# Two-layer graph kernel: first stage in chunks of 128 partitions, selection matrices six visits ahead, middle-stage biases added by VectorE

**Trace summary.** The page is one execution under the profiler, slowest core; times in us unless marked ns, Lnnn a source line. Parts: engine busy times, 40 slices in busy tenths (PEclk is TensorE's granted clock), DMA queues, the critical chain, the costliest instruction groups (busy, mean ns, idle before and its releaser), DMA issues. The chain is left out here.

```text
span 4693.9 us, 69009 instructions
## 1 busy us (share of the span) xinstructions
PE 3124.0 (67%) x9972; PEld 1992.0 (42%) x9972; DVE 2477.5 (53%) x8664; ACT 1816.0 (39%) x5309; POOL 3278.0 (70%) x3457
## 2 busy tenths in 40 slices
PE   1067777777777777777756777676777776767750
PEld 1035445445444544544433444444444444444420
DVE  4355555555555555555534444454545454544458
ACT  2201111111111111111115666666666665666656
POOL 3077777777777777777627777777777777777755
PEclk9578888888888888888767777777777777777775
DMA  4444444444444444444414444444444444444439
GB/s 152 152 118 129 131 131 128 130 132 128 128 131 126 123 127 128 125 128 128 113 48 109 109 108 109 109 109 109 108 109 109 110 109 109 109 109 109 109 104 272
DMA packets 355838, 570.97 MB, mean 122 GB/s; under 512 B 149739, under 2 KB 243556, under 8 KB 355496
## 3 DMA queue, kind: packets, MB, share of 16 engines
q0 software_dynamic: 163392, 438.99, 34.8%
q1 hardware_dynamic: 129194, 63.22, 5.1%
q10 hardware_dynamic: 62942, 66.14, 4.2%
HBM read 512.35 MB, written 57.31 MB: 121 GB/s over the span
## 5 line engine op out<-in xcount | busy, mean ns | idle before, releaser
L740 POOL DMA_INDIRECT ring<-table,idx_st x3320 | 3144.2, 947 | 1294.3 <-issue 1256.0
L940 PE MATMUL bank<-ring,onehot 128*128 128x257 f32 x3320 | 1184.7, 484 | 627.4 <-DVE onehot L1031 587.3
L1200 PE MATMUL bank<-ring,onehot 128*128 128x257 f32 x3320 | 1302.3, 529 | 193.7 <-ACT onehot L1256 193.3
L940 PEld LDWEIGHTS bank<-ring,onehot 128*128 128x128 f32 x3320 | 690.9, 231 | 1001.5 <-DVE onehot L1031 801.4
L1364 DVE SCALAR_TENSOR_TENSOR acc<-acc,fcol,bank 128x257 f32 x1660 | 800.2, 482 | 568.1 <-PE bank L1200 456.6
L1021 DVE TENSOR_TENSOR acc<-acc,bank 128x257 f32 x1660 | 701.9, 423 | 704.3 <-PE bank L940 568.8
L1256 ACT ACTIVATE onehot<-work,wcol,nwcol 128x128 f32<-128x128 f32 x1660 | 801.7, 483 | 550.2 <-DVE acc L1364 528.1
L1200 PEld LDWEIGHTS bank<-ring,onehot 128*128 128x128 f32 x3320 | 756.8, 254 | 523.1 <-ACT onehot L1256 338.5
L1249 ACT ACTIVATE work<-iota,loc_st 128x128 f32<-128x128 f32 x1660 | 634.2, 388 | 14.7 <-ACT nwcol L1240 0.2
L1031 DVE TENSOR_SCALAR onehot<-iota,loc_st 128x128 f32<-128x128 f32 x1660 | 480.6, 303 | 0.6 <-DVE acc L1056 0.6
L1169 PE MATMUL bank<-ident,ring 128*17 128x128 f32 x98 | 37.1, 378 | 438.4 <-DMA ring<-table,idx_st 438.4
(11 more groups left out here) (247 smaller groups left out, 2289.5 us busy)
## 6 DMA issues: line engine op xcount, KB each, us to landing
ring<-table,idx_st POOLq DMA_INDIRECT x3320
table<-work ACTq DMA_DIRECT2D x98, 129.0 KB
mid<-work ACTq DMA_DIRECT2D x98, 128.0 KB, 2.6
ring<-table SPq DMA_DIRECT2D x14, 896.0 KB
ring<-mid SPq DMA_DIRECT2D x14, 896.0 KB, 7.5
ring<-in_x SPq DMA_DIRECT2D x20, 625.0 KB
table<-ring ACTq DMA_DIRECT2D x20, 625.0 KB
work<-table ACTq DMA_DIRECT2D x97, 128.0 KB
```

What stands on the lines that cost most here:

```text
L740: pool.indirect_dma_start(rows[:, k, i * RW:i * RW + width], None, table, bass.IndirectOffsetOnAxis(idx_st[k][:, i:i + 1], 0)).then_inc(s_ ...
L940: nc.tensor.matmul(psum[VB[(k + i) % VIS]][:, 0:ACW], onehot[(k + i) % 4][:, :], rows[:, k, i * RW:i * RW + ACW], start=True, stop=True).t ...
L1200: nc.tensor.matmul(psum[VB[(k + i) % VIS]][:, 0:ACW], onehot[(k + i) % 4][:, :], rows[:, k, i * RW:i * RW + ACW], start=True, stop=True).t ...
```

**Old kernel.**

| what | value |
|---|---|
| median of the timed runs | 4684.68 us |
| the profiled execution's own time, and its span | 4695.75 us, 4693.9 us |
| TensorE clock granted, mean | 0.783 |
| PE, DVE, ACT, POOL busy | 67%, 53%, 39%, 70% |
| setup | 0 to about 220 us |
| first gather stage with drain and tail | about 220 to 2433 us |
| second gather stage and its drain | about 2433 to 4600 us |
| last stage | about 4600 to 4694 us |

**Computes.**

```python
h = relu(layernorm(x))
seg = segment_sum(h[src], dst); cnt = segment_sum(1, dst)
x = x + concat(h, seg / max(cnt, 1)) @ W_left + b_left + h @ W_right
h = relu(layernorm(x))
z = h @ W.T + b                                    # second layer
hh = z / norm(z) * sigmoid(h @ mag_w.T + mag_b) * 1.5
scores = hh[src] @ a_s + hh[dst] @ a_t
w = segment_softmax(scores, dst)
y = hh + segment_sum(hh[src] * w, dst)
x = x + clip_norm(tanh(norm(y)) * y / norm(y), 0.95)
```

**Patch.** The first stage reads 14 chunks of 128 partitions times 7 rows (the last overlaps the one before it), in a new order among the index steps. In the first gather stage the selection matrices have eight buffers and are built six visits ahead, across group borders, and the loop of visits has `n` turns instead of `n + 2`. The biases `b0` and `b1` are no longer TensorE products with a row of ones: VectorE adds them from copies on all partitions, `b0` to `xb` and `b1` while it copies the second layer's product from PSUM to a new buffer `zb`. The middle steps have other places among the visits, and ScalarE's `deviation_a` comes ahead of `rows_b`.

```diff
-    CP, CK = 125, 5
-    CR = N // CP
-    CHUNKS = CR // CK
+    CK = 7
+    CHUNKS = -(-N // (P * CK))
+    def chunk_row(c):
+        return min(c * P * CK, N - P * CK)
...
-        x_chunks = x.rearrange("(p r) c -> p r c", p=CP)
-        h_chunks = table0.rearrange("(p r) c -> p r c", p=CP)
+        def chunk_of(table, c):
+            return table[chunk_row(c):chunk_row(c) + P * CK, :].rearrange("(p j) c -> p j c", j=CK)
...
-                sp.dma_start(xbuf[c % XB], x_chunks[:, c * CK:(c + 1) * CK, :]).then_inc(s_xl[c % XB], 16)
+                sp.dma_start(xbuf[c % XB], chunk_of(x, c)).then_inc(s_xl[c % XB], 16)
...
             def store(c):
                 act.wait_ge(s_h, CK * (c + 1))
-                act.dma_start(h_chunks[:, c * CK:(c + 1) * CK, :], xbuf[c % XB]).then_inc(s_ps[c % XB], 16)
+                if c == CHUNKS - 1:
+                    act.wait_ge(s_ps[(c - 1) % XB], ((c - 1) // XB + 1) * 16)
+                act.dma_start(chunk_of(table0, c), xbuf[c % XB]).then_inc(s_ps[c % XB], 16)
...
             chunk(0)
             block_ends()
+            ranks()
+            visit_steps()
+            visit_rows()
+            bias_products()
             chunk(1)
-            ranks()
-            chunk(2)
-            visit_steps()
-            chunk(3)
-            visit_rows()
-            chunk(4)
             layer_weights()
             offsets()
-            for c in range(5, 9):
+            for c in range(2, 5):
                 chunk(c)
             senders()
-            chunk(9)
             sender_columns()
-            for c in range(10, 13):
-                chunk(c)
+            chunk(5)
+            chunk(6)
             receivers()
-            chunk(13)
             receiver_columns()
-            chunk(14)
+            chunk(7)
             run_links()
-            chunk(15)
             run_tables()
-            for c in range(16, CHUNKS):
+            for c in range(8, CHUNKS):
                 chunk(c)
...
+        extra = [sb(f"extra{i}", [P, P]) for i in range(4)]
+        HOT = 8
+        AHEAD = 6
+        hot0 = onehot + extra
+        def hot_of(k, i):
+            return hot0[(k * GV + i) % HOT][:, :]
...
                 if there(b):
                     squares_b(*b)
                     inverse_b(*b)
+                if there(a):
+                    deviation_a(*a)
+                if there(b):
                     rows_b(*b)
                 if there(a):
-                    deviation_a(*a)
                     normal_a(*a)
...
             def squares_b(k, q, m):
-                act.wait_ge(s_zb, k + 1)
-                z = psum[banks(k)[3]]
+                act.wait_ge(s_z, k + 1)
+                z = zb[q]
...
                 to = psum[banks(k)[2]][:, 0:D]
-                nc.tensor.matmul(to, ones[0:1, :], b0_row[:, :], start=True, stop=False)
...
-                    pe.wait_ge(s_yb, k)
+                    pe.wait_ge(s_z, k)
                 to = psum[banks(k)[3]][:, 0:D + 3]
-                nc.tensor.matmul(to, ones[0:1, :], b1_row[:, :], start=True, stop=False)
...
+            def biased(k, q, m):
+                dve.wait_ge(s_in[q], m * 32 + 32)
+                nc.vector.tensor_tensor(xb[q], xb[q], b0_bc[:, :], ALU.add).then_inc(s_xb, 1)
+
+            def product(k, q, m):
+                dve.wait_ge(s_zb, k + 1)
+                nc.vector.tensor_tensor(zb[q], psum[banks(k)[3]][:, 0:D + 3], b1_bc[:, :], ALU.add).then_inc(s_z, 1)
...
+            def hot(r, k, g, i):
+                if i == 0:
+                    dve.wait_ge(s_meta0[k], r * 32 + 32)
+                if k * GV + i < HOT // 2 and later(r):
+                    dve.wait_ge(s_prod0, g * GV + i - HOT // 2 + 1)
+                nc.vector.tensor_scalar(hot_of(k, i), iota[:, :], loc_st[k][:, i:i + 1], None, ALU.is_equal).then_inc(s_hot0, 1)
+
             def group(r, k, g):
                 n = visits_of(g)
                 a, b = rank(r, k, LAG), rank(r, k, LAG + 1)
-                dve.wait_ge(s_meta0[k], r * 32 + 32)
+                kn = k + 1
                 if there(a):
                     count(*a, g * GV)
-                for i in range(n + 2):
-                    if i < n:
-                        nc.vector.tensor_scalar(onehot[(k + i) % 4][:, :], iota[:, :], loc_st[k][:, i:i + 1], None,
-                                                ALU.is_equal).then_inc(s_hot0, 1)
-                    if i >= 2:
-                        add(k, i - 2, g * GV + (i - 2))
-                    if i == 8 and there(b):
+                for i in range(n):
+                    add(k, i, g * GV + i)
+                    if i + AHEAD < n:
+                        hot(r, k, g, i + AHEAD)
+                    elif not (isinstance(g, int) and g == GROUPS - 1):
+                        hot(r + kn // SLOTS, kn % SLOTS, g + 1, i + AHEAD - n)
+                    if i == 4 and there(a):
+                        biased(*a)
+                    if i == 5 and there(b):
+                        product(*b)
+                    if i == 7 and there(b):
                         guard_b(*b)
-                    if i == 9 and there(a):
+                    if i == 8 and there(a):
                         middle(*a)
+                        statistics(*a)
+                    if i == 9 and there(b):
+                        scale_b(*b)
                     if i == 10 and there(a):
-                        statistics(*a)
-                    if i == 11 and there(b):
-                        scale_b(*b)
-                    if i == 12 and there(a):
                         shift_a(*a)
                 dve.engine_nop().then_inc(s_free0[k], 16)
```

More of the change, by code:

```diff
@@ L46, in build_program @@
     EPAD = P + E + PAD_BACK
-    CP, CK = 125, 5
-    CR = N // CP
-    CHUNKS = CR // CK
-    assert CP * CR == N and CHUNKS * CK == CR
+    CK = 7
+    CHUNKS = -(-N // (P * CK))
     XB = 6
+    def chunk_row(c):
+        return min(c * P * CK, N - P * CK)
     def dram(name, shape, dt=fp32):
@@ L138, in build_program @@
         assert ACC_USED <= BLOCKS * ACW
-        xbuf = [ring[0:CP, c * CK * D:(c + 1) * CK * D].rearrange("p (j c) -> p j c", j=CK) for c in range(XB)]
+        xbuf = [ring[:, c * CK * D:(c + 1) * CK * D].rearrange("p (j c) -> p j c", j=CK) for c in range(XB)]
         assert XB * CK * D <= SLOTS * GV * RW
@@ L153, in build_program @@
         w1 = sb("w1", [P, 2, D + 3])
-        b0_row = sb("b0_row", [1, D])
-        b1_row = sb("b1_row", [1, D + 3])
+        b0_bc = sb("b0_bc", [P, D])
+        b1_bc = sb("b1_bc", [P, D + 3])
         attn_col = sb("attn_col", [P, 2, 2])
         b1_col = sb("b1_col", [P, 2])
+        b1_attn = sb("b1_attn", [P, 2, 2])
         recv = sb("recv", [P, BLOCKS])
@@ L168, in build_program @@
         junk = sb("junk", [P, 1])
-        work = sb("work", [P, 4612])
+        work = sb("work", [P, 5136])
         wat = [0]
@@ L176, in in_work @@
             wat[0] += width
-            assert wat[0] <= 4612
+            assert wat[0] <= 5136
             return t
@@ L187, in build_program @@
         yb = [in_work(RW) for _ in range(2)]
+        zb = [in_work(D + 4)[:, 0:D + 3] for _ in range(2)]
         pen_st = [work[0:GV, k * (2 * P + 1):(k + 1) * (2 * P + 1)] for k in range(SLOTS)]
@@ L201, in build_program @@
         onehot = [sb(f"onehot{i}", [P, P]) for i in range(4)]
+        extra = [sb(f"extra{i}", [P, P]) for i in range(4)]
+        HOT = 8
+        AHEAD = 6
+        assert AHEAD <= LAST_VISITS and SLOTS * GV % HOT in (0, 4)
+        hot0 = onehot + extra
+        def hot_of(k, i):
+            return hot0[(k * GV + i) % HOT][:, :]
         idx_st = [sb(f"idx_st{k}", [P, GV], i32) for k in range(SLOTS)]
@@ L250, in build_program @@
         s_w1 = sem("s_w1")
+        s_b1 = sem("s_b1")
         s_cleared = sem("s_cleared")
@@ L336, in act_setup @@
             act.dma_start(wraw, w_att.rearrange("(h o) n -> o h n", o=P)).then_inc(s_wload, 16)
-            act.dma_start(b0_row[:, :], b_left.rearrange("(o n) -> o n", o=1)).then_inc(s_wload, 16)
-            act.dma_start(b1_row[:, 0:D], b_att.rearrange("(o n) -> o n", o=1)).then_inc(s_wload, 16)
-            act.dma_start(b1_row[:, D:D + 1], mag_b.rearrange("(o n) -> o n", o=1)).then_inc(s_wload, 16)
+            act.dma_start(b0_bc[:, :], b_left.rearrange("(o n) -> o n", o=1).broadcast_to([P, D])).then_inc(s_wload, 16)
+            act.dma_start(b1_bc[:, 0:D], b_att.rearrange("(o n) -> o n", o=1).broadcast_to([P, D])).then_inc(s_wload, 16)
+            act.dma_start(b1_bc[:, D:D + 1], mag_b.rearrange("(o n) -> o n", o=1).broadcast_to([P, 1])).then_inc(s_wload, 16)
             with nc.allow_non_contiguous_dma("vectors as columns"):
@@ L350, in deviations @@
                 act.wait_ge(s_st, CK * (c + 1))
-                nc.scalar.activation(rstd[c % 2][0:CP, :], stat[c % 2][0:CP, :, 1], ACT.Ln, bias=eps[0:CP, 0:1])\
+                nc.scalar.activation(rstd[c % 2][:, :], stat[c % 2][:, :, 1], ACT.Ln, bias=eps[:, 0:1])\
```

(53 more changed lines are left out.)

**After the run.** The kernel now needs 3.6% less time.

After the change the kernel takes 4516.52 us (median of 4 runs, 4515.28 to 4520.05), against 4685.66 us for the kernel before on the same chip: a ratio of 0.964, 95% interval 0.962 to 0.965. The prediction was 4525 us.

The account below looks back on a forecast made before the run. The prediction took a chain of phases to set the time, with GpSimd's gathers setting the pace inside gather stages. From 4685 us it took 80 (setup), 36 (waits) and 43 (drain): about 4525 us, range 4490 to 4575.

Parts of the forecast that it names:

- 80 us in setup: Setup: transfers over 128 partitions near 270 GB/s, VectorE the next limit near 120 us, first gather near 140 us: 80 us won.
- 36 in waits: First gather stage: GpSimd waits for ring slots freed late, as TensorE waits for selection matrices; built six ahead, 36 us won.
- 43 in the drain: After the last gather: consumers one group behind finish about 20 us later, not 62: 43 us won.
- the index work and waits: Setup, VectorE: some 35 us of index work, and waits, beside 98 statistics of about 0.65 us each, near 120 us.
- the leaving bias products and the new additions: Tail of the first gather stage: bias products that leave it about pay for the new additions.
- The forecast's rival: First gather stage: added in-order VectorE work makes groups 23.5 us, not 21.6; costs 190 us, about 4790 us; slower: chance 0.04.
- the 16 that had been forecast: First gather stage: VectorE, with two more additions of 0.42 us per group, stays near 16 us of a group's 21.3.

**Why the prediction was right in its sum, and where one of its steps was wrong.**

The kernel took 4516.5 us in place of 4685.7, 169 us less; the forecast was 4525 us, from 80 us in setup, 36 in waits and 43 in the drain. The main cause of the gain is the setup's transfers over 128 partitions in place of 125: they won 95 us. The step that failed is the cause given for the waits of GpSimd.

**Setup.** The forecast was that the transfers would run near 270 GB/s in place of 132, that VectorE would be the next limit near 120 us, and that 80 us would be won. The mechanism held and its size was low: 283 GB/s, first gather at 125.2 us in place of 220.2, 95 us won. The last statistics were done at 111.4 us, so the index work and waits had been counted too long, and the first gather came 14 us after that and not 20. With the chunks put back to 125 partitions, in the new order, the rate fell to 133 GB/s, the first gather came at 234.3 us and the kernel took 4627.3 us, 111 more. The new setup alone took the kernel before from 4692.0 to 4563.0 us. The old share of busy DMA engines, 0.32, is close to 5/16 (0.31). The Trainium skill (DMA: Bandwidth & Descriptors, "Why a DMA increments its semaphore by 16 and not by 1") says that a transfer runs on the largest number of engines up to 16 that divides the slowest dimension on both of its sides, which is 5 for 125 partitions and 16 for 128. The trace agrees: the share stood at 0.32 with 125 partitions, and at 0.78 with 128, more than 12 engines' worth.

**Waits of GpSimd.** The forecast was that 36 us of GpSimd's waits for ring slots came from selection matrices built late, and that six visits ahead would win them. 29 us were won, but the step failed in its cause, and that its size came out near is luck. With matrices only two visits ahead, and VectorE adding the biases, the kernel took 4518.3 us, the same as the change, although TensorE's weight loads waited 186 us in 400 for matrices (157 us before) and its products 86 us (100 before). With the old loop and only the new setup the gathers took 2079.8 us in place of 2111.3, although the wait of the weight loads stood at 152 us. The mistake was to take the longest wait of an engine that has slack as the price of the stage. Late matrices can cost time: with the biases on TensorE, going from six visits ahead to two took the kernel from 4523.8 to 4674.6 us. They are only one part of what a group takes the consumers, and the whole is what counts.

GpSimd sets the pace at 21.3 us a group, and consumers (TensorE, VectorE and ScalarE, which work on the gathered rows) at 21.3 or less cost it nothing. Slower ones fall back a little with each group, the ring of four groups hides this until it is full, and then GpSimd waits. From the first addition of the stage to the last, the old loop took 22.0 us a group in the kernel before and 21.6 with the new setup alone, and the changed loop 21.2. So GpSimd waited 38 us for slots in the first and 3 us in the second, and both still had over 50 additions left at the end. What made the same loop slower in the kernel before than with the new setup, 31.5 us over the gathers, isn't settled: the setup also changes where tiles and code lie, the bias products there read other rows, and no run took these apart. The kernel before itself varied from 4672.3 to 4710.1 us over 21 executions, where the change stayed within 5 us over four.

**Drain.** The forecast was that faster consumers would be one group behind at the last gather instead of three, with the last addition 20 us later in place of 62, and 43 us won. This held: 53 additions were left before and 20 after, the last 63 and 19 us after the last gather, and 52 us were won. The new loop of the first gather stage is worth just this drain: with the new setup and the old loop the kernel took 4563.0 us, 46.5 more than with the whole change, its last addition came 59 us after the last gather, and its stretch to the second stage was 97 us against 49.5. The 9 us beyond the forecast are the tail, where the leaving bias products and the new additions had been set off against each other. From the last addition to the second stage's first gather it took 38.7 us before and 30.4 with the change. With the biases back on TensorE it took 37.4 us, and the kernel 7 us more: where the last blocks pass alone, a bias product takes up to 1.2 us of TensorE and an addition 0.42 us of VectorE. TensorE's granted clock was also lower in that tail, 0.57 against 0.70 with the change, and these two were not taken apart.

**The parts overlap.** Matrices six visits ahead, and biases on VectorE, each bring the consumers of the changed loop to GpSimd's pace. With one of them undone the kernel took 4518.3 or 4523.8 us, with both undone 4674.6 us, 158 more than with the change: GpSimd waited 118 us for slots and 51 additions were left at the end. Judged one at a time from the finished kernel, both would have looked worthless but for the 7 us of the tail. The 158 us are not their gain over the kernel before: the old loop, with neither part and the same setup, took 4563.0 us, 112 us less than the changed loop with both undone. It has the middle steps in other places and builds each matrix ahead of an addition and not behind it, and which of these counts was not separated.

**The way to the other side.** The forecast's rival was that two more additions of 0.42 us in VectorE's order would make a group 23.5 us. With every second gather left out the changed loop ran at 17.6 us per group, 3.7 us under GpSimd's 21.3: it was never close. VectorE was busy 13.3 us of a group's 21.3 (250 us in 400), not the 16 that had been forecast. The same loop with both parts undone did fall behind, at 22.7 us per group (1660 additions in 2220.6 us), near the rival's 23.5 but without the added VectorE work.

**What to carry to other kernels.**

A stage with a fixed pace-setter has a threshold: consumers' savings count only until they keep its pace. Where they don't, the lag fills the ring first, then the pace-setter waits, and what is in the ring at the end is paid as a backlog. So look at the backlog when the last transfer is issued (here 53 additions), not only at the waits inside the stage. Undo parts of such a change one by one and together, since two parts that can each reach the threshold hide one another; and read the share of busy DMA engines against the partition count before blaming the memory.

**What the runs showed of the hardware.**

- Loads and stores of 125 partitions ran at 132 to 133 GB/s with a DMA share of 0.32, with 5 rows of 1 KB per partition and with 7. Those of 128 partitions with 7 rows ran at 283 GB/s and 0.78 where VectorE was busy 8 us in 10 (60 to 110 us), and at 382 GB/s with all engines busy from 100 to 111 us.
- An indirect DMA of 128 rows cost GpSimd 0.95 us and a pause of 0.30 us, 1.25 us, in every kernel, whether it gathered 256 or 258 columns. From the first to the last of 1660 it was 2075 to 2078 us in the second stages and 2077 to 2082 in the first stages without waits for slots.
- VectorE stood still for up to 4.3 us with no releaser in the trace, 9 times in 1400 to 2200 us of the kernel before (34.0 us in all), which is once per four groups, as often as its loop turns. With the new setup alone it was 9 times and 32.0 us, so this stop is not what separates these two. Its cause is not shown.
- TensorE's mean granted clock in 1200 to 1600 us was 0.81 before and 0.75 after, where it had no bias products and paused once per group for rows (69.1 us in 19 pauses).
